# A two-role attention kernel on eight cores: the last two tiles, the projection and the start of the convolution rearranged

## Chip, cores and metric

The kernel runs on eight cores of one Trainium2 chip. Each core works for itself; there is no exchange between them. The metric is the device time of the slowest core in microseconds (us), as the median of several runs.

## What is computed

`x` is (2, 384, 96, 96), all float32. First an attention of two kinds, whose outputs are concatenated over channels, then a convolution on its result, with normalisations and residuals (cut to what matters):

```python
def _lofi(x, Wl_q, Wl_kv, Wl_proj, bl_proj):       # 6 heads of 32, keys from 2x2 means: 2304 keys, 9216 queries
    q = (x.reshape(Bx, N, C) @ Wl_q).reshape(Bx, N, L_HEADS, HEAD_DIM).transpose(0, 2, 1, 3)
    xp = x.reshape(Bx, Hx // WS, WS, Wx // WS, WS, C).mean(axis=(2, 4))
    ...
    attn = jax.nn.softmax(jnp.einsum('bhnd,bhmd->bhnm', q, k) * SCALE, axis=-1)
    out = jnp.einsum('bhnm,bhmd->bhnd', attn, v)
    ...
    return out @ Wl_proj + bl_proj
...
    x = x + _L0_conv_ref(_gn(x), ...)      # the two attentions, concatenated over channels
    x = x + _L1_conv_ref(_gn(x), L1_conv_offset)
    return x
```

`_hifi` is attention in windows of 2x2 pixels for the other 6 heads. With x1 = x + attention(group norm of x), the second half adds to x1 a depthwise 5x5 Gaussian convolution of the group-normalised x1 (8 groups in a core's 96 channels), shifted per block of 8 channels by an offset.

## The kernel before

Per batch element four cores work: two of role LOW (even cores) and two of role HIGH (odd cores); every core yields 96 of the output channels. A LOW core computes the whole attention of the 6 low heads, projects it to its own 96 channels, adds `x_mine`, and convolves. HIGH cores do the windows, then run the same projection and convolution.

The LOW attention has 36 tiles (head t // 6, chunk t % 6 of 1536 queries). A tile has 18 key blocks (`kb`) of 128 keys, 54 score units of 128x512 (`scores`, L1245), 9 pairs of key blocks. ScalarE takes the exponential of each unit into `probs`, a ring of 14 slots; TensorE multiplies it with v (`weigh`, L1260, one pair behind) and meanwhile searches the maxima of the next tile (L1241), which VectorE reduces. The denominators: POOL joins the two blocks of a pair by a DMA that adds (`join`, L1401) and sums pairs into `prob_sum` (L1424); in pair 5 of the next tile `fold` (L1290) takes `prob_sum` through a matmul with ones, ScalarE moves it (`move_sum`), VectorE transposes, inverts, transposes back, and POOL multiplies (`divide`, L1426) into the single buffer `o_norm`. SyncE stores that (`save_o`, L1138) to `attention_out` in DRAM. In tile 35 POOL takes only pairs 0 to 3 and TensorE sums blocks 8 to 17 itself (`sum_last`, L1280).

Each engine's instructions run in program order, and a wait holds all behind it. SyncE's list at the end of the tiles is written out by hand: `load_att(c)` (L1153) brings 192 rows of a chunk from DRAM into freed slots of `probs` as one transfer, and the chunk with tile 35's rows comes in three.

The projection (L1336) is 18 units, a chunk c and a group j of 32 channels, chunk by chunk: two k-steps of four matmuls. VectorE adds a unit to `xb` (which holds `x_mine` plus bias) in two instructions (L1549) and takes statistics (L1553). SyncE and ScalarE store x1 to DRAM in pieces, and when all of it is stored, SyncE loads it as 4 images of 24 channels with y on the partitions (L1613, L1615). VectorE and TensorE compute the group scales, VectorE normalises each image (L1702), TensorE does two passes for each of 12 blocks of 8 channels (`first` L1641, `second` L1652), ScalarE copies between them (L1681), VectorE adds (L1710), SyncE stores.

## Time and profile before

| | us |
|---|---|
| median of 3 runs | 1650.27 (1647.87 to 1657.78) |
| the profiled execution | 1647.02 |
| its span on the slowest core, core 0 | 1645.2 |
| cores 2, 4, 6 (LOW) | 1641.8, 1642.2, 1641.1 |
| cores 1, 3, 5, 7 (HIGH) | 578.2, 576.9, 570.1, 576.5 |
| busy on core 0: PE, DVE, ACT, POOL | 1497.0, 1396.9, 1196.8, 1366.3 |

All times in a row count from the start of the span. PE is TensorE, PEld its weight loads, DVE VectorE, ACT ScalarE, POOL GpSimd, SP SyncE; a q behind a name is that engine's sequencer issuing a DMA. In brackets or behind a bar stands how long the engine was idle ahead of the instruction and what ended that. A matmul of float32 leaves two records, so x8 is four matmuls. PEclk is the granted TensorE clock, 1.00 for 2.4 GHz and 0.50 for 1.2 GHz.

### The profile page before, as it was taken

The numbers are of one execution on the slowest core, as the hardware profiler recorded it, in microseconds if no ns is written. First come the engines' busy times: TensorE is split into PE (matmuls) and PEld (weight loads), VectorE is DVE, ScalarE is ACT, GpSimd is POOL, SyncE is SP. The second block draws the span as 40 slices with busy tenths as digits, with TensorE's granted clock in tenths as the row PEclk, the third lists the DMA queues.
The fourth block names the chain that finished last, engine by engine and source line by source line (L and its number), as shares of the span: only waits on it lengthen the run. The fifth ranks groups of instructions, "written<-read, shape, count | busy, mean of one in ns | idle before, by whom it ended". The sixth has DMA issues, their size and how long they took to land. (4 is left out here: it accounts for less than half of the span.)

```text
span 1645.2 us, 53254 instructions; the slowest of 8 cores (570.1 to 1645.2 us)
## 1 busy us (share of the span) xinstructions
PE 1497.0 (91%) x23474; PEld 772.5 (47%) x23474; DVE 1396.9 (85%) x1494; ACT 1196.8 (73%) x2187; POOL 1366.3 (83%) x670
## 2 busy tenths in 40 slices
PE   0288698999999999999999999999999999999958
PEld 0144343454644444544445654545554554443318
DVE  7778787999999999998999999999998989997244
ACT  2378275788888888887888888888888878888602
POOL 3467246899999999999999999999999999999600
PEclk9999898999999999999999999999999999999979
DMA  9857397889899999999989999999989999988875
GB/s 299 266 168 227 102 218 150 170 181 191 183 189 196 189 189 190 188 204 184 186 182 184 205 188 189 191 188 185 203 178 189 184 187 189 191 182 178 195 205 132
DMA packets 115128, 312.47 MB, mean 190 GB/s; under 512 B 53994, under 2 KB 66890, under 8 KB 113770
## 3 DMA queue, kind: packets, MB, share of 16 engines
q0 software_dynamic: 40896, 223.36, 68.4%
q1 hardware_dynamic: 72354, 82.98, 17.8%
q8 instruction: 185, 3.03, 0.7%
...
## 5 line engine op out<-in xcount | busy, mean ns | idle before, releaser
L1488 DVE TENSOR_REDUCE part_max<-max_ps 128x1 f32<-128x1024 f32 x945 | 1117.9, 1217 | 108.9 <-PE max_ps L1241 101.3
L1351 ACT ACTIVATE probs<-score_ps 128x512 f32<-128x512 f32 x1944 | 1045.0, 598 | 215.5 <-PE score_ps L1256 214.7
L1424 POOL TENSOR_TENSOR prob_sum<-prob_sum,probs 128x1536 f32<-128x1536 f32 x247 | 952.4, 3856 | 13.8 <-DMA probs<-probs 8.0
L1256 PE MATMUL score_ps<-q_ring,k_ring 98*32 98x512 f16 x7776 | 667.3, 382 | 16.5 <-DMA q_ring<-maxima 15.5
L1241 PE MATMUL max_ps<-k_ring,q_ring 96*32 96x512 f16 (+1 forms) x8400 | 590.4, 360 | 15.1 <-PEq L1773 9.2
L1267 PE MATMUL out_ps<-probs,v_ring 128*32 128x384 f32 x5184 | 543.0, 488 | 0.1
L1256 PEld LDWEIGHTS score_ps<-q_ring,k_ring 98*32 98x32 f16 x7776 | 232.1, 96 | 318.1 <-issue 117.3
L1405 POOL DMA_DIRECT2D probs<-probs x284 | 313.3, 1144 | 53.0 <-PE out_ps L1267 49.8
L1241 PEld LDWEIGHTS max_ps<-k_ring,q_ring 96*32 96x32 f16 x8400 | 248.1, 97 | 232.3 <-issue 69.3
L1267 PEld LDWEIGHTS out_ps<-probs,v_ring 128*32 128x32 f32 x5184 | 174.9, 111 | 107.2 <-issue 3.6
L1424 POOL TENSOR_TENSOR prob_sum<-probs 128x1536 f32<-128x1536 f32 x36 | 127.6, 3545 | 18.5 <-issue 18.4
L1432 POOL TENSOR_TENSOR o_norm<-out_sb,recip 128x384 f32<-128x384 f32 x36 | 53.7, 1493 | 12.5 <-DMA attention_out<-o_norm 12.5
L863 POOL TENSOR_TENSOR pool<-lxn 128x384 f32<-128x384 f32 x18 | 28.6, 1587 | 41.4 <-DVE pl L881 21.7
L863 POOL TENSOR_TENSOR pool<-pool,lxn 128x384 f32<-128x384 f32 x36 | 51.8, 1438 | 2.8
L1366 ACT ACTIVATE sum_sb<-score_ps 128x384 f32<-128x384 f32 x35 | 17.2, 491 | 50.7 <-PE score_ps L1276 50.7
L264 PE MATMUL g_ps<-mean_sq,to_g 128*32 128x2 f32 x6 | 0.5, 192 | 58.7 <-DVE mean_sq L219 58.7
L760 PE MATMUL lring_ps<-lxh,wh 128*128 128x512 f16 (+2 forms) x126 | 34.1, 365 | 14.6 <-DVE lxl L876 14.6
L211 DVE BATCH_NORM_STATS2 gn_stats<-pieces 128x6 f32<-128x512 f32 x54 | 32.7, 678 | 8.0 <-DMA pieces<-x 7.9
L876 DVE TENSOR_TENSOR lxl<-lxn,lxh 128x1536 f16<-128x1536 f32 x18 | 37.7, 2102 | 1.7 <-ACT lxh L825 1.7
L1462 DVE STREAM_TRANSPOSE sum_t<-sum_sb 128x384 f32<-128x384 f32 x36 | 20.5, 570 | 19.2 <-ACT sum_sb L1366 10.5
L1473 DVE STREAM_TRANSPOSE recip<-recip_t 128x384 f32<-128x384 f32 x36 | 20.5, 569 | 17.2 <-ACT recip_t L1377 17.2
L1276 PE MATMUL score_ps<-prob_sum,ones 128*32 128x384 f32 x280 | 30.1, 498 | 5.0 <-POOL prob_sum L1424 5.0
...
## 6 DMA issues: line engine op xcount, KB each, us to landing
probs<-probs POOLq DMA_DIRECT2D x284, 768.0 KB, 7.7
x_ring<-x SPq DMA_DIRECT2D x18, 768.0 KB, 7.1
...
attention_out<-o_norm SPq DMA_DIRECT2D x36, 192.0 KB
...
```

The source lines that it names most:

```text
L211: nc.vector.bn_stats(stats[:, ct, at:at + 6], pieces[:, n % BUFS, i * STAT:(i + 1) * STAT])\
L760: last = nc.tensor.matmul(ring_ps[row:row + rows, bank, 0:width], (wh, wl)[a][:, ct, col + first:col + first + rows], src[b][:, ct, at:at ...
L863: nc.gpsimd.tensor_tensor(pool4[:, ct, :], first, view[:, i], ALU.add).then_inc(summed, 1)
L876: nc.vector.tensor_tensor(xl[:, s % 2, ct, :], xn[:, ct, :], xh[:, s % 2, ct, :], ALU.subtract).then_inc(xl_done, 1)
L1241: last = nc.tensor.matmul(max_ps[strip * D:(strip + 1) * D, b, to:to + n], q_ring[0:3 * D, t % SLOTS, col:col + D], k_ring[0:3 * D, t // C ...
L1256: last = nc.tensor.matmul(score_ps[strip * D:(strip + 1) * D, n % SCORE_BANKS, :], k_ring[0:3 * D + 2, t // CHUNKS % 2, col:col + D], q_ri ...
L1267: last = nc.tensor.matmul(out_ps[quarter * D:(quarter + 1) * D, 0:QUARTER], v_ring[:, t // CHUNKS % 2, kb * D:(kb + 1) * D], slot(t, kb)[: ...
L1351: nc.scalar.activation(probs[:, kb % RING, at:at + BANK], score_ps[:, n % SCORE_BANKS, :], ACT.Exp, scale=SCALE).then_inc(drained, 1)
L1405: pool.dma_start(slot(t, 2 * pair), slot(t, 2 * pair + 1), accum_op=ALU.add).then_inc(paired[turn % 3], 16)
L1424: nc.gpsimd.tensor_tensor(whole, first, slot(t, 2 * pair), ALU.add).then_inc(adds_done, 1)
L1432: nc.gpsimd.tensor_tensor(o_norm[:, :], out_sb[:, t % 2, :], recip[:, :], ALU.mult).then_inc(o_ready, 1)
L1488: nc.vector.tensor_reduce(out, src, AX.X, ALU.max).then_inc(last_read if ends_tile(g) else max_read, 1)
```

## The change

- Tile 35 has no joins and no sums on POOL: TensorE sums all its 18 key blocks. Its probabilities use slots 0 to 5 only, so that the other slots are free for attention rows. `fold(34)` moves from pair 5 to pair 7 of tile 35.
- Tiles 34 and 35 are not stored. Their `o_norm` (now two buffers) has another order of columns, and chunks 4 and 5 take their last 32 input rows from it by one matmul with a block-diagonal weight `w_last`. Attention rows are loaded in twelve pieces, the first three in tiles 32 to 34 into a new buffer `early`.
- The projection goes by groups: the three units of chunk 0 run inside tile 35 (pairs 0, 1, 2, behind the second score unit), then chunks 1 to 5 of group 0, of group 1, of group 2. Statistics of group 0 suffice for the scales of image 0, whose load follows chunk by chunk.
- ScalarE normalises the images and adds the bias to `xb`, one piece a tile in tiles 2 to 19. The convolution is emitted in the same block, without the barrier before it.

```diff
+    xc_first, xc_second = images_in(early, 0, 1), images_in(prob_sum, 0, 1)
+    xn, res, xc_rest = images_in(spent, 0, 2), images_in(spent, 2 * IMAGE, N), images_in(spent, (2 + N) * IMAGE, N - 2)
+    mid = early[0:S, IMAGE:IMAGE + 2 * CP * S].rearrange("p (a c x) -> p a c x", a=2, c=CP)
+    def xc(n):
+        return (xc_first[:, 0], xc_second[:, 0])[n] if n < 2 else xc_rest[:, n - 2, :, :]
...
+    def first_image(sp, c):
+        if c == 0:
+            sp.wait_ge(proj_done, GROUPS)
+        sp.wait_ge(x1_in[c], 16)
+        at = slice(c * S // len(x1_in), (c + 1) * S // len(x1_in))
+        sp.dma_start(xc_first[at, 0, :, :], image(x1_dram, 0)[at]).then_inc(c_in[0], 16)
+    def next_image(sp, n):
+        if n < N - 1:
+            sp.wait_ge(x1_rest[n - 1], 16 * len(x1_in))
+        sp.dma_start(xc(n), image(x1_dram, n)).then_inc(c_in[n], 16)
...
+        pe.wait_ge(added, 13)
+        first(0)
+        pe.wait_ge(added, 15)
+        first(1)
+        group_sums(pe, 1)
+        second(0)
+        first(2)
+        pe.wait_ge(sums_read, 2)
+        second(1)
+        spread(pe, 1)
+        second(2)
+        first(3)
+        for m in range(POS, N * POS):
+            if m + 1 < N * POS:
+                first(m + 1)
+            second(m)
...
+        take_root(0)
+        normalise(0)
+        for m in range(N * POS):
+            if m == 2:
+                take_root(1)
+            if m == POS:
+                normalise(1)
+            if m % POS == 1 and POS < m < N * POS - POS:
+                normalise(m // POS + 1)
+            act.wait_ge(first_done, m + 1)
+            if m >= 2:
+                act.wait_ge(second_done, m - 1)
+            nc.scalar.copy(mid[:, m % 2, :, :].rearrange("s (h c) t -> s h (c t)", h=2),
+                           mid_ps[0:S, m % 2, :, 0:BC * S]).then_inc(mid_done, 1)
...
+        squares(dve, 1)
+        chain(dve, 1, 0)
+        chain(dve, 1, 1)
+        finish(0, 0)
+        chain(dve, 1, 2)
+        for n in range(N):
+            for j in range(n == 0, POS):
+                finish(n, j)
...
-    LAST_ADDED = 4
     JOINED = PAIRS - 1
+    LATE_FROM = TILES - 2
+    LAST_RING = 6
...
-    PROJ_BANKS = MAX_BANKS - 1
-    KEPT = 2 * LAST_ADDED
-    HOME = [8, 4, 10, 6, 12, 0]
+    PROJ_BANKS = 6
+    EARLY = {(0, 0): 0, (0, 1): 1, (1, 0): 2}
+    HOME = {(1, 1): 6, (2, 0): 7, (2, 1): 8, (3, 0): 9, (3, 1): 10, (4, 0): 11, (4, 1): 12, (5, 0): 13, (5, 1): 3}
+    PROJECT_AT = {0: 0, 1: 1, 2: 2}
+    FOLD_BEFORE_LAST, MOVE_BEFORE_LAST, SPREAD_BEFORE_LAST = 7, 45, 51
+    SUMS_AFTER, SPREAD_GROUPS_AFTER = 9, 12
+    CHAIN_AFTER = (9, 10, 12)
+    PROJECTED = [(0, j) for j in range(GROUPS)] + [(c, j) for j in range(GROUPS) for c in range(1, CHUNKS)]
...
+            return probs[:, (KB * t + kb) % RING if t < TILES - 1 else kb % LAST_RING, :]
+        def quarter_of(t, part, i):
+            if t < LATE_FROM:
+                return part[:, i * QUARTER:(i + 1) * QUARTER]
...
+            return part.rearrange("p (a s n) -> p s a n", a=4, s=4)[:, i]
...
+            return (2, 3, 2)[u] if u < GROUPS else 1 + u % PROJ_BANKS
...
+            def load_att(c, kt):
+                n = att_rows(c, kt)
+                sp.dma_start(home(c, kt)[0:n], att_dram[kt * MINE:kt * MINE + n, c * QT:(c + 1) * QT]).then_inc(att_in[c], 16)
+            def rows_through(t):
+                for i in (t - 1, t):
+                    sp.wait_ge(o_saved[i % 2], saves_through(i))
...
+                    if t == TILES - 4:
+                        rows_through(TILES // 2 - 1)
+                        load_att(0, 0)
+                    if t == TILES - 3:
+                        load_att(1, 0)
+                    if t == TILES - 2:
+                        rows_through(TILES - CHUNKS)
+                        load_att(0, 1)
+                rows_through(TILES - 3)
+                for pair, rows_next in ((5, ((1, 1), (2, 0))), (6, ((2, 1), (3, 0))), (7, ((3, 1), (4, 0)))):
+                    sp.wait_ge(adds_done, adds_through(LATE_FROM, pair))
+                    for c, kt in rows_next:
+                        load_att(c, kt)
+                sp.wait_ge(adds_done, adds_through(LATE_FROM, 8))
+                sp.wait_ge(kept_used[0], 1)
+                load_att(4, 1)
+                load_att(5, 0)
+                sp.wait_ge(kept_used[1], 16)
+                load_att(5, 1)
+            def save_x1(u):
+                c, j = PROJECTED[u]
+                sp.wait_ge(added, u + 1)
+                sp.dma_start(x1_rows(c, j), xb[:, c, j, :]).then_inc(x1_in[c] if j == 0 else x1_rest[j - 1], 16)
+            for u in range(GROUPS):
+                save_x1(u)
             for c in range(CHUNKS):
-                sp.wait_ge(added, GROUPS * (c + 1))
-                for strip in range(0, STRIPS, 2):
-                    sp.dma_start(rows(x1_dram, c, strip), xb[strip * D:(strip + 1) * D, c, :, :]).then_inc(x1_saved, 16)
+                conv.first_image(sp, c)
+            for u in range(GROUPS + CHUNKS - 1, len(PROJECTED)):
+                save_x1(u)
+                if PROJECTED[u] == (CHUNKS - 1, 1):
+                    conv.next_image(sp, 1)
+            for n in (2, 3):
+                conv.next_image(sp, n)
+            conv.sync(sp)
...
+                if t == TILES - 1:
+                    sum_kept(t, kb)
...
+            def sum_kept(t, kb):
+                first = KB - 1 if t == LATE_FROM else 0
+                ins = sum_quarters(t, late_sums(t), slot(t, kb), kb == first, t == TILES - 1 and kb == KB - 1)
+                ins.then_inc(kept_used[t - LATE_FROM], 1)
+            def fold_before_last(t):
+                sum_kept(t, KB - 1)
+                pe.wait_ge(adds_done, (PAIRS - 1) * (t + 1))
+                sum_quarters(t, late_sums(t), prob_sum[:, t % 2, :], False, True).then_inc(late_summed, 1)
+            def project(u):
+                c, j = PROJECTED[u]
+                bank = proj_bank(u)
+                if j == 0:
+                    pe.wait_ge(att_in[c], 16 * KT)
+                if u == GROUPS - 1:
+                    pe.wait_ge(added, 1)
+                if u >= GROUPS + 3:
+                    pe.wait_ge(added, max(u - PROJ_BANKS + 1, GROUPS))
+                for kt in range(KT):
+                    n = att_rows(c, kt)
+                    att = home(c, kt)[0:n].rearrange("p (a wy wx) -> p a wy wx", a=4, wx=IMW // 2)
+                    for strip in range(STRIPS):
+                        last = nc.tensor.matmul(banks[strip * D:(strip + 1) * D, bank, 0:SPAN], w_out_sb[0:n, kt, j * D:(j + 1) * D],
+                                                att[:, :, ROWS * strip:ROWS * (strip + 1), :], start=kt == 0, stop=kt == KT - 1 and c < CHUNKS - 2)
+                if c >= CHUNKS - 2:
+                    if j == 0:
+                        pe.wait_ge(w_last_in, 16 * STRIPS)
+                        pe.wait_ge(last_ready[c % 2], 16 * STRIPS)
+                    last = nc.tensor.matmul(banks[:, bank, 0:SPAN], w_last[:, j, :], o_norm[:, c % 2, :], start=False, stop=True)
+                last.then_inc(proj_done, 1)
...
-                        if t > 0 and pair == FOLD_PAIR:
+                        if 0 < t <= LATE_FROM and pair == FOLD_PAIR:
...
+                            if t == TILES - 1 and i == 1:
+                                if pair in PROJECT_AT:
+                                    project(PROJECT_AT[pair])
+                                if pair == FOLD_BEFORE_LAST:
+                                    fold_before_last(LATE_FROM)
...
+            for u in range(GROUPS, len(PROJECTED)):
+                project(u)
+                if u == SUMS_AFTER:
+                    conv.group_sums(pe, 0)
+                if u == SPREAD_GROUPS_AFTER:
+                    conv.spread(pe, 0)
+            conv.tensor(pe)
...
+                if t == TILES - 1 and u // PER_KB >= LAST_RING:
+                    if u % PER_KB == 0:
+                        act.wait_ge(kept_used[1], u // PER_KB - LAST_RING + 1)
...
+            def add_bias(n):
+                c, j = n // GROUPS, n % GROUPS
+                if n == 0:
+                    act.wait_ge(x_in, 16 * STRIPS * (CHUNKS + GROUPS))
+                nc.scalar.activation(xb[:, c, j, :], xb[:, c, j, :], ACT.Identity, bias=bias[:, j:j + 1]).then_inc(biased, 1)
...
+                        if u == BIAS_AFTER and 0 <= t - BIAS_TILE < CHUNKS * GROUPS:
+                            add_bias(t - BIAS_TILE)
...
+            for u in range(GROUPS, GROUPS + CHUNKS - 1):
+                c, j = PROJECTED[u]
+                act.wait_ge(added, u + 1)
+                act.dma_start(x1_rows(c, j), xb[:, c, j, :]).then_inc(x1_in[c], 16)
+            conv.scalar(act)
...
-                if t > 0:
-                    pool.wait_ge(o_saved, 16 * t)
-                nc.gpsimd.tensor_tensor(o_norm[:, :], out_sb[:, t % 2, :], recip[:, :], ALU.mult).then_inc(o_ready, 1)
+                if t > 1:
+                    pool.wait_ge(o_saved[t % 2], saves_through(t - 2))
+                nc.gpsimd.tensor_tensor(o_norm[:, t % 2, :], out_sb[:, t % 2, :], recip[:, :], ALU.mult)\
+                  .then_inc(*((o_ready, 1) if t < LATE_FROM else (last_ready[t % 2], 16 * STRIPS)))
...
-                    for pair in range(pairs_added(t)):
-                        if pair < JOINED:
+                    for pair in range(PAIRS):
+                        if pair < JOINED and t < TILES - 1:
                             join(t, pair)
-                        if pair > JOIN_LEAD:
+                        if pair > JOIN_LEAD and t < TILES - 1:
                             add(t, pair - JOIN_LEAD)
                         if pair < JOIN_LEAD and t > 0:
                             add(t - 1, PAIRS - JOIN_LEAD + pair)
                         if pair == DIVIDE_PAIR and t > 0:
                             divide(t - 1)
-                for pair in range(LAST_ADDED - JOIN_LEAD, LAST_ADDED):
-                    add(TILES - 1, pair)
-                divide(TILES - 2)
...
+            def add_x(u):
+                c, j = PROJECTED[u]
+                if u == 0:
+                    dve.wait_ge(biased, CHUNKS * GROUPS)
+                dve.wait_ge(proj_done, u + 1)
+                view = xb[:, c, j, :].rearrange("p (wy dy wx dx) -> p dy dx wy wx", dy=2, dx=2, wx=IMW // 2)
+                got = banks[:, proj_bank(u), 0:SPAN].rearrange("p (dy dx wy wx) -> p dy dx wy wx", dy=2, dx=2, wx=IMW // 2)
+                for dy in range(2):
+                    ins = nc.vector.tensor_tensor(view[:, dy], got[:, dy], view[:, dy], ALU.add)
+                ins.then_inc(added, 1)
+                dve.wait_ge(added, u + 1)
+                nc.vector.bn_stats(stats[:, j, c, :], xb[:, c, j, :]).then_inc(stat_done, 1)
...
+            for u in range(GROUPS, len(PROJECTED)):
+                add_x(u)
+                for part, after in enumerate(CHAIN_AFTER):
+                    if u == after:
+                        conv.chain(dve, 0, part)
+                if PROJECTED[u][0] == CHUNKS - 1:
+                    aggregate(PROJECTED[u][1])
+                    if PROJECTED[u][1] == 0:
+                        conv.squares(dve, 0)
+            conv.vector(dve)
```

## Rows read from the trace of the kernel before

**Rows 1.** Head of the page: the span and the range over the cores.
```profile
span 1645.2 us, 53254 instructions; the slowest of 8 cores (570.1 to 1645.2 us)
```
**Rows 2.** Stretches: length, busy time (instructions) per engine, PEclk, DMA share, GB/s.
```profile
1400.00:1440.00 40.00, 39.12 (x672) 18.61 (x668) 36.37 (x38) 32.55 (x62) 38.69 (x19) 1.00 0.93 189
...
1520.00:1522.00 2.00, 1.92 (x32) 0.51 (x24) 2.00 (x1) 2.00 (x5) 2.00 (x1) 1.00 0.97 206
...
1526.00:1528.00 2.00, 2.00 (x32) 0.57 (x24) 2.00 (x1) 2.00 (x5) 2.00 (x2) 1.00 0.00 0
1578.00:1584.00 6.00, 5.87 (x40) 1.88 (x44) 1.08 (x4) 0.00 (x0) 0.00 (x0) 0.51 0.34 109
```
**Rows 3.** Timeline, start of tile 35: start, duration, engine, line, what, [idle before].
```profile
1515.57 1.45 PE L1256 MATMUL score_ps<-q_ring,k_ring 98*32 98x512 f16 x12 [2.79 <-DMA q_ring<-maxima]
...
1517.32 1.01 POOL L1432 TENSOR_TENSOR o_norm<-out_sb,recip 128x384 f32<-128x384 f32 x1
...
1518.35 0.58 SPq L1142 DMA_DIRECT2D attention_out<-o_norm  x1
...
1536.41 1.51 PE L1276 MATMUL score_ps<-prob_sum,ones 128*32 128x384 f32 x8 [3.45 <-POOL prob_sum L1424]
```
**Rows 4.** Timeline, PE in the second half of tile 35.
```profile
1541.85 0.82 PE L1276 MATMUL max_ps<-probs,ones 128*32 128x384 f32 x8
...
1543.14 0.82 PE L1267 MATMUL out_ps<-probs,v_ring 128*32 128x384 f32 x8
```
**Rows 5.** Timeline behind tile 35: projection and the last inverse.
```profile
1557.37 15.65 PE L1336 MATMUL max_ps<-probs,w_out_sb 96*32 96x384 f32 x192
...
1559.58 0.58 DVE L1473 STREAM_TRANSPOSE recip<-recip_t 128x384 f32<-128x384 f32 x1 [0.59 <-ACT recip_t L1377]
...
1578.13 10.79 PE L1336 MATMUL max_ps<-probs,w_out_sb 96*32 96x384 f32 x96 [5.11 <-DMA probs<-attention_out]
```
**Rows 6.** The chain of work that ended last: start, duration, what.
```profile
1605.54 5.41 PE mid_ps L1641 x32
...
1612.49 1.36 PE mid_ps L1641 x16
...
1641.09 0.95 DVE res L1710
```
**Rows 7.** DMA issues of 1518 to 1519.5 and 1581 to 1583: KB, us to landing.
```profile
probs<-probs POOLq DMA_DIRECT2D x1, 768.0 KB, 7.5
...
probs<-attention_out SPq DMA_DIRECT2D x1, 192.0 KB, 2.8
```
**Rows 8.** Groups of instructions: busy, mean ns, idle before.
```profile
L1549 DVE TENSOR_TENSOR xb<-max_ps,xb 128x192 f32<-128x192 f32 x36 | 11.0, 349 | 11.9 <-PE max_ps L1336 11.7
...
L1553 DVE BATCH_NORM_STATS2 x_bn<-xb 128x6 f32<-128x384 f32 x18 | 8.8, 546 | 0.0
...
L817 ACT ACTIVATE lxn<-x_ring,shift,mean_rstd 128x768 f32<-128x768 f32 x30 | 31.1, 1091 | 1.2 <-DVE lxl L876 1.2
```
**Rows 9.** By line: L1397 (landing), L1613 (landing), L1615 (issue ns), L1619 (landing).
```profile
DMA to landing us min/median/max: 2.8/7.2/12.6
...
DMA to landing us min/median/max: 9.5/9.5/9.5
...
L1615 SPq DMA_DIRECT2D xc<-x x3: 3740/4647/5210, 1594.5 to 1604.5; - x3
...
out<-res SPq DMA_DIRECT2D x3, 864.0 KB, 5.3
```
**Rows 10.** Line L1358 with its waiters (none listed); of L1366, who waited.
```profile
L1358 ACT ACTIVATE out_sb<-out_ps x36: 491/491/510, 257.3 to 1556.3; 128x384 f32<-128x384 f32 x36
...
who waited for it (us, times):
busy tenths in 40 slices 0000000000000000000000000000000000000000
...
  PEld score_ps L1256: 9.2, 35
```

511 lines of the change are left out of this document (243 added, 268 removed).

## Prediction

> **What bounds the kernel now.** I read the spans of the cores first: the slowest takes 1645.2 us, the quickest 570.1 us [rows 1]. The quick ones are the odd cores with the window role; only the low role's program counts. Between 300 and 1500 us TensorE is the full engine; a 40 us window of it shows PE 39.12, POOL 38.69 and a DMA share of 0.93 [rows 2]. The change touches this stretch only with work on ScalarE (busy 32.55 of 40) and three loads. Everything else lies behind 1500 us, so I read the timeline there.
>
> Tile 35 begins at 1515.57, when its maxima have come back from DRAM; PE was idle 2.79 us before. It stops again for 3.45 us at 1536.41 for POOL's last sum of tile 34 [rows 3]. From there each key block costs PE a sum and three scores in 1.29 us (1541.85 to 1543.14), half each, and a weighing, which has the records of a sum: 1.94 us a block, without a gap [rows 4]. The projection starts at 1557.37, runs 12 units (a chunk and a channel group, 16 records) in 15.65 us, waits 5.11 us for rows of tile 34 that went to DRAM and back, and does the last six units [rows 5]. The convolution starts at 1605.54 [rows 6]. I call the projection's start behind tile 35 T; T = 1557.4 before, and 48.1 us lie between T and the convolution. That one is a chain of PE alone, 1.36 us a block of 16 records, 24 blocks, with the sums taken over 3.16 us before the span's end (1645.2 - 1642.04) [rows 6].
>
> **Tile 35, part by part.** Removed: tile 35's joins and sums on POOL, the fold in pair 5 with its 3.45 us wait, VectorE's bias. Added to PE: sums of key blocks 0 to 7, and three projection units of 1.29 us (15.65/12). After the first two scores PE has left in tile 35: 52 scores at 0.217 (three in 0.65) = 11.3; 20 weighings, 18 sums and two fold steps, 40 x 0.645 = 25.8; three units = 3.9. Together 41.0 us at full clock. The fold's later place (pair 7) costs no wait: POOL's last sum of tile 34 was there at 1536.4 and now has two joins fewer ahead of it, while PE reaches pair 7 after 1550.
>
> The new wait is in front of all this. project(0) stands behind the second score of tile 35, so PE reaches it at 1515.57 + 0.86 (two scores at half clock) = 1516.4. It needs att_in[0], whose second load SyncE issues only after save_o(33), and that waits for divide(33): POOL makes it at 1517.32, the save is issued at 1518.35 for 0.58 [rows 3]. So the load is issued at 1518.9 at the earliest. Behind PE's wait are queued the rest of tile 35's scores, ScalarE's exponentials on them and VectorE's first addition. How long 576 KB take has no row: from below a 192 KB load on a quiet queue lands in 2.8 us, and 384 KB more at the 206 GB/s of 1520 to 1522 take 1.9 us, so 4.7 us, 1523.6; from above, the join of 768 KB issued at 1518.26 lands in 7.5 us, and with the 192 KB save in front 10 us, 1529 [rows 7]. The DMA engines are 0.97 busy from 1520 to 1522 and idle from 1526 [rows 2]; the join is nearest in size and has to be shared with: 7 us, 1526. PE so idles 9.6 us. Behind the 5.11 us of idle time PEclk is 0.51 (1.2 GHz) from 1578 to 1584 [rows 2], which lost 2.9 us. Behind the 2.79 us the three scores take 1.45 us in place of 0.65 and full clock is back a few us later [rows 3]. I take 2.2 us (1.3 to 2.9). T = 1526.0 + 41.0 + 2.2 = 1569.2, 11.8 us later than before.
>
> **The projection.** Left are 15 units, 19.35 us. Chunks 4 and 5 take their last 32 rows from o_norm in SBUF by one more matmul of 128x384 in each of six units. Its price has no row at 128x128; four concurrent ones of 32 columns take 0.645 us, and the convolution's 96x96x96 ones take 0.17 each for 96 columns, four times that is 0.68. Bounds 0.32 and 1.3, I take 0.645: 3.9 us. PE is through at T + 23.2. Nothing of it waits: the last rows of tile 35 are in o_norm at about T + 4 (turned back by 1560.16, which is T + 2.8 [rows 5], and a division of 1.01 [rows 3]), and PE wants them at T + 6.5. VectorE starts at T + 2.8: 15 times two additions of 0.349 and statistics of 0.546 = 18.7 [rows 8], three aggregations 0.8, and the chain of group 0, an estimate of 3 us for 16 small instructions; T + 25.3 at the earliest. It and PE end together; with PE's two small group matmuls the first convolution block starts at T + 24.0. That is 24.1 us saved against 48.1.
>
> **Image 0** must be there: chunk 5 of group 0 is added at T + 8.4, its save lands 3 to 7 us later, the small load another 3 [rows 7, 9], T + 18; VectorE has scales at T + 18.5; ScalarE's normalisation is two instructions of 96x1152; 128x768 with bias and scale take 1.09 [rows 8], so between 1.1 and 1.6, I take 1.4 each, 2.8 in all. T + 21.3, hidden.
>
> **The convolution.** Four blocks (first 0, 1, second 0, first 2), second 1, second 2, and the two small matmuls: 6 x 1.36 + 0.8 = 9.0, T + 33.0. Image 1's scales come out of VectorE at T + 31.4, its normalisation ends at T + 34.2: 1.2 us of PE idle. The 18 blocks left take 24.5: T + 58.7, 59.0 with ScalarE's copy behind image 2's normalisation. Now image 2. SyncE issues image 1 when group 1's saves have landed (T + 17.6 added, 3.5 to land, T + 21), and the five saves of group 2 stand behind it in the same queue. An image issued behind another holds SyncE for 4.65 us (median), so the saves go out from T + 26 to T + 28.5 and land at T + 31.5; then image 2 is issued. The first image of before lands in 9.5 us; a store of the same size in 5.3 us [rows 9]. The load of the same form is nearer, but it had three others beside it: 8.5 us, T + 40. It is wanted at T + 36.3, and PE then starts second(4) at T + 43.6 instead of T + 39.9: 3.7 us, with 2.0 us of half clock behind it. The last block ends at T + 59.0 + 3.7 + 2.0 = T + 64.7, and 0.98 (last addition) and 3.16 more make the span: T + 68.8 = 1638.0.
>
> The rule that bears on this term, told apart from the sum: the Trainium skill, "DMA: Bandwidth & Descriptors", section "Anatomy of one DMA — SWDGE (gpsimd) path", gives a DMA 2.0 us and its bytes at 436 GB/s. By that page an image of 884,736 bytes would take 4.0 us and be at T + 35.5, in time, and the sum would lose its 5.7 us. The same page of the Trainium skill, section "Specifications", says that transfers in pieces under 512 B miss the line rate, which speaks against loads whose rows are 384 B; the trace's 9.5 us for such an image agrees with that rather than with 4.0 [rows 9].
>
> **Costed at nothing.** Eighteen bias instructions on ScalarE, one a tile in tiles 2 to 19, about 0.6 us: ScalarE's copy out_sb of 0.49 us sits in the same stream once a tile, and nobody is shown to wait for it [rows 10], and ScalarE has 7 us of slack in 40 [rows 2]. Without that cover it costs its length. Three loads of 576 KB in tiles 32 to 34 behind save_o: the DMA share of 0.93 leaves room for 2.8 us of 40 and each needs some 2.5; the save of tile 32's turn leaves 18 us before the next maxima. Nine small DMAs at the start stand ahead of move_max(1); at about the 0.32 us that an issue takes at least they are 3 us of SyncE, which has most of tile 0 for them. Saves alternating between two o_norm buffers: no wait to remove before the end.
>
> **Sum.** T later 11.8, projection to convolution shorter by 24.1, convolution and end longer (68.8 - 24.0 = 44.8 against 1645.2 - 1605.54 = 39.7) by 5.1: -7.2 us. Against the profiled run's 1647.02 us that is 1639.8; that run is 3.25 us under the median of 1650.27, so the median comes to 1643 us.
>
> **Rivals.**
> Forecast (0.55): 9.6 us at project(0) and a late image 2; 1643, own range 1636 to 1650.
> A, transfers faster than I take them (0.25): the load lands at 1523 (-3) and, at the store's 5.3 us, image 2 is at T + 36.8, hidden but for 0.5 us (-5.2): 1635; with less half clock too (-1.5 to -3) 1632. The DMA engines idle from 1526 speak for it, the 9.5 us against. The Trainium skill's fit named above would lead here as well.
> B, round trips slower (0.14): ScalarE's saves landed in 7.2 us at the median and 12.6 at most [rows 9]. At 12.6 and 9.5, image 0 is at T + 30.5 and PE waits 9 us; 1652.
> C, the other side (0.06): the bias instructions stall the score banks. It needs 0.4 us of PE each (7.2/18) to undo the gain, 1.3 us each to be over 1% slower, 1667. PE's weight loads waiting 9.2 us on 35 sum_sb copies, 0.26 each, speak for a little; the out_sb row against [rows 10].
>
> Less than 1% either way is about what a measurement cannot tell from no change: 1634 to 1667. Faster takes the better half of A and a tail of the forecast, 0.23; slower the worst of C, 0.04; the rest 0.73. The range joins A's and B's ends: 1630 to 1653.
>
> **What would show it.** project(0)'s matmul behind an idle time of 7 to 12 us for DMA early<-attention_out; no wait for POOL in tile 35; the 15 units without a DMA wait; last scores to first conv block 24 us; ScalarE's xn waiting for DMA on image 2. No PE idle at project(0) would make it wrong by 10 us; idle in tiles 2 to 19 that rows of before lack would point to C.

## The result, and the profile after

Runs of the changed kernel: 1668.64 us median (1660.68 to 1738.75, 4 runs); the kernel before beside them 1649.07 us. The ratio is 1.0095, 95% interval 1.0059 to 1.0132. The forecast was 1643 us, inside 1630 to 1653: the time went the other way and left the range. The profiled execution took 1660.68 us. Some executions of any of these kernels, such as the one of 1738.75 us, are slower as a whole with a lower granted clock on the cores of one die; the ratios here and below leave them out, the medians do not.

The page's head and two stretches, with the columns of [rows 2]:

```profile
span 1658.9 us, 53431 instructions; the slowest of 8 cores (597.3 to 1658.9 us)
...
1400.00:1440.00 40.00, 40.00 (x688) 23.70 (x684) 37.20 (x39) 33.43 (x64) 38.83 (x19) 1.00 0.93 189
...
1600.00:1604.00 4.00, 4.00 (x45) 3.58 (x45) 2.29 (x9) 1.61 (x3) 0.00 (x0) 1.00 0.28 96
```

The long stretch is that of before [rows 2]; the HIGH cores are some 25 us longer and still 1050 us short of the end. The loss lies behind 1500. Timeline of TensorE, POOL and SyncE there (start, duration, [idle before]), with two stretches of it:

```profile
1513.80 0.62 PE L1575 MATMUL banks<-q_ring,k_ring 98*32 98x512 f16 x8
1518.72 1.70 POOL L1801 TENSOR_TENSOR o_norm<-out_sb,recip 128x384 f32<-128x384 f32 x1
1520.45 0.56 SPq L1440 DMA_DIRECT2D attention_out<-o_norm  x1
1521.11 0.42 SPq L1460 DMA_DIRECT2D early<-attention_out  x1
...
1520.00:1522.00 2.00, 0.00 (x0) 0.00 (x0) 0.00 (x0) 0.00 (x0) 2.00 (x3) 0.50 0.26 48
1522.00:1528.00 6.00, 0.00 (x0) 0.00 (x0) 0.00 (x0) 0.00 (x0) 5.86 (x2) 0.50 0.99 214
...
1531.04 2.79 PE L1627 MATMUL banks<-early,w_out_sb 96*32 96x384 f32 x16 [16.62 <-DMA early<-attention_out]
...
1574.28 0.81 PE L1627 MATMUL banks<-early,w_out_sb 96*32 96x384 f32 x8
...
1580.52 1.63 PE L1627 MATMUL banks<-probs,w_out_sb 96*32 96x384 f32 x16
1582.08 0.91 PE L1633 MATMUL banks<-o_norm,w_last 128*128 128x384 f32 x2
1582.92 0.85 PE L1627 MATMUL banks<-early,w_out_sb 96*32 96x384 f32 x8
...
1600.49 2.88 PE L1035 MATMUL banks<-taps,probs 96*96 96x96 f32 x32
1616.79 4.82 PE L1035 MATMUL banks<-taps,probs 96*96 96x96 f32 x32 [7.14 <-ACT probs L1095]
1633.29 2.88 PE L1046 MATMUL banks<-taps,early 96*96 96x96 f32 x16 [8.95 <-ACT early L1111]
```

T is 1574.28; in front of it PE stood 16.62 us at project(0). While it stood, the DMA engines were at first a quarter busy (0.26, 48 GB/s, around the save), then full for 6 us (0.99, 214 GB/s): the load of 576 KB runs beside a join of 768 KB that POOL issues at 1519.66. From the first convolution block (T + 26.2) to the end it takes 58.4 us, of which 16.1 are two waits, for the normalised images 1 and 2. Who was late shows on SyncE and ScalarE, same view (`probs<-x x2` are images 2 and 3, `prob_sum<-x` is image 1):

```profile
1577.70 6.51 ACTq L1765 DMA_DIRECT2D x<-xb  x5
...
1597.64 2.59 ACT L1095 ACTIVATE probs<-early,conv_norm 96x1152 f32<-96x1152 f32 x2 [9.30 <-DMA early<-x]
...
1578.17 16.57 SPq L1003 DMA_DIRECT2D early<-x  x6
1594.79 4.43 SPq L1520 DMA_DIRECT2D x<-xb  x5
1608.14 0.31 SPq L1008 DMA_DIRECT2D prob_sum<-x  x1
1608.50 5.90 SPq L1520 DMA_DIRECT2D x<-xb  x5
1623.46 2.44 SPq L1008 DMA_DIRECT2D probs<-x  x2
```

ScalarE had issued group 0's last save by 1584.2; SyncE stood in image 0's six loads, each behind a save's landing, until 1594.7 (T + 20.5). Group 1's five saves went out only then and had landed at 1608.1, 13.3 us after the first was issued; group 2's took 15.0 us (1608.50 to 1623.46). The chain of work that ended last has these as its longest pieces:

```profile
1521.11 9.89 DMA early<-attention_out
...
1598.10 10.02 DMA x<-xb
...
1612.86 10.58 DMA x<-xb
1623.46 6.43 DMA probs<-x
```

While only the saves run the DMA engines are far from full: a share of 0.28, 96 GB/s (1600 to 1604). 0.28 of 16 engines is 4.5. A stretch of the kernel before in which SyncE saves x1, and its row of DMA issues (KB, median us to landing), beside that of the changed kernel:

```profile
1582.00:1586.00 4.00, 4.00 (x44) 1.42 (x40) 1.50 (x5) 0.00 (x0) 0.00 (x0) 0.76 0.80 236
...
x<-xb SPq DMA_DIRECT2D x12, 144.0 KB, 2.8
```

Before, a save takes one strip: 32 channels are its slowest dimension. The changed kernel's takes four strips at once, `"c (s n) -> s c n"`, and its slowest dimension has the size 4. That gave the theory: **the saves are slow because their shape puts them on 4 DMA engines.** Its rivals: many transfers are slow whatever their shape; or SyncE's order alone delays them. One row of before seems to speak against the theory: ScalarE's saves there also take one strip each and landed in 7.2 us at the median [rows 9]. But the slow ones were issued between 1562 and 1577, when the engines were full (a share of 0.90 to 1.04); those from 1586 on landed in 3.2 us.

The account of the 13.7 us of span (1658.9 against 1645.2): T later by 16.9, T to the convolution shorter by 21.9 (26.2 against 48.1), the rest longer by 18.7 (58.4 against 39.7).

### The profile page after: what moved, and what is told of

Read it like the earlier page. It is cut to its first block, busy times and chain, and to the rows that moved or that the text cites. A ratio compares the mean times of both kernels' runs of the same rounds, so it can differ in the third digit from the quotient of the medians.

```text
span 1658.9 us, 53431 instructions; the slowest of 8 cores (597.3 to 1658.9 us)
## 1 busy us (share of the span) xinstructions
PE 1504.3 (91%) x23546; PEld 785.9 (47%) x23546; DVE 1375.4 (83%) x1501; ACT 1216.5 (73%) x2214; POOL 1351.4 (81%) x663
## 3 DMA queue, kind: packets, MB, share of 16 engines
q1 hardware_dynamic: 72990, 83.03, 17.6%
## 4 chain that ended last, share of the span: by engine, by line
PE 30%; POOL 29%; DMA 22%; issue 3%; DVE 2%; SPq 1%; ACT 0%; POOLq 0%; DVEq 0%; ACTq 0%
POOL prob_sum L1793 27%; DMA probs<-probs 16%; PE banks L1575 9%; PE banks L1586 9%; PE banks L1560 8%; DMA maxima<-max_split 2%; POOL probs L1774 2%; PE banks L1627 1%; PE banks L1595 1%; DMA q_ring<-maxima 1%; DVE part_max L1857 1%; DMA x<-xb 1%; SPq L1430 1%; PE banks L1046 1%; DMA early<-attention_out 1%
## 5 line engine op out<-in xcount | busy, mean ns | idle before, releaser
L1703 ACT ACTIVATE probs<-banks 128x512 f32<-128x512 f32 x1944 | 1047.2, 599 | 223.2 <-PE banks L1575 221.7
L1857 DVE TENSOR_REDUCE part_max<-banks 128x1 f32<-128x1024 f32 x945 | 1117.8, 1217 | 107.4 <-PE banks L1560 100.3
L1575 PE MATMUL banks<-q_ring,k_ring 98*32 98x512 f16 x7776 | 667.2, 381 | 10.0 <-DMA q_ring<-maxima 9.2
L1560 PE MATMUL banks<-k_ring,q_ring 96*32 96x512 f16 (+1 forms) x8400 | 591.8, 360 | 15.0 <-PEq L1969 9.1
L1586 PE MATMUL banks<-probs,v_ring 128*32 128x384 f32 x5184 | 543.3, 487 | 0.0
L1575 PEld LDWEIGHTS banks<-q_ring,k_ring 98*32 98x32 f16 x7776 | 235.3, 96 | 303.8 <-issue 126.0
L1560 PEld LDWEIGHTS banks<-k_ring,q_ring 96*32 96x32 f16 x8400 | 251.6, 97 | 228.8 <-issue 68.2
L1586 PEld LDWEIGHTS banks<-probs,v_ring 128*32 128x32 f32 x5184 | 176.9, 111 | 106.2 <-issue 2.7
L1718 ACT ACTIVATE sum_sb<-banks 128x384 f32<-128x384 f32 x34 | 16.7, 492 | 48.4 <-PE banks L1595 48.4
L1595 PE MATMUL banks<-probs,ones 128*32 128x384 f32 x424 | 44.1, 485 | 0.0
L1829 DVE STREAM_TRANSPOSE sum_t<-sum_sb 128x384 f32<-128x384 f32 x36 | 20.5, 570 | 24.3 <-ACT sum_sb L1727 23.9
L876 DVE TENSOR_TENSOR lxl<-lxn,lxh 128x1536 f16<-128x1536 f32 x18 | 37.4, 2084 | 1.1 <-ACT lxh L825 1.1
```

Of the source, the lines that this page charges most:

```text
L876: nc.vector.tensor_tensor(xl[:, s % 2, ct, :], xn[:, ct, :], xh[:, s % 2, ct, :], ALU.subtract).then_inc(xl_done, 1)
L1560: last = nc.tensor.matmul(max_ps[strip * D:(strip + 1) * D, b, to:to + n], q_ring[0:3 * D, t % SLOTS, col:col + D], k_ring[0:3 * D, t // C ...
L1575: last = nc.tensor.matmul(score_ps[strip * D:(strip + 1) * D, n % SCORE_BANKS, :], k_ring[0:3 * D + 2, t // CHUNKS % 2, col:col + D], q_ri ...
L1586: last = nc.tensor.matmul(out_ps[quarter * D:(quarter + 1) * D, 0:QUARTER], v_ring[:, t // CHUNKS % 2, kb * D:(kb + 1) * D], quarter_of(t, ...
L1595: ins = nc.tensor.matmul(to[quarter * D:(quarter + 1) * D, :], ones[:, :], quarter_of(t, part, quarter), start=first, stop=last)
L1703: nc.scalar.activation(slot(t, u // PER_KB)[:, at:at + BANK], score_ps[:, n % SCORE_BANKS, :], ACT.Exp, scale=SCALE).then_inc(drained, 1)
```

## The experiments

Profiles are of the slowest core unless said; lengths are counted from T, because T itself moves between cores and chips (1554.5 to 1574.4 in the two runs of late_batch). The numbers of core 0 of all runs, worked out from the timelines (wait = idle in front of project(0); image 1 and image 2 = when SyncE issues that image's load):

```
                    ratio to before        wait   image 1  image 2  conv. to end  T to end
changed kernel      1.0095 (1.0059-1.0132) 16.6   T+33.9   T+49.2   58.4          84.6
after_again         1.0105 (1.0077-1.0132) 16.4   T+33.8   T+49.1   58.4          84.8
late_proj           0.9990 (0.9969-1.0011)  -     T+34.2   T+49.6   58.0          84.8
batch               1.0011 (0.9981-1.0041) 16.7   T+26.3   T+35.2   43.2          69.8
late_batch          0.9928 (0.9895-0.9962)  1.8   T+25.6   T+35.0   45.2          71.4
halves              one run, 1688.71 us    16.8   T+46.7   T+71.3   77.6         107.2
save4               1.0063 (1.0041-1.0086) 14.9   T+33.2   T+48.3   58.4          84.6
strips              1.0070 (1.0045-1.0095) 17.1   T+30.8   T+46.0   55.3          81.6
act1                1.0077 (1.0044-1.0109) 16.5   T+31.6   T+46.8   52.3          81.7
act_strips          1.0059 (1.0039-1.0079) 16.9   T+29.9   T+45.4   54.5          80.7
act_strips1         1.0055 (1.0030-1.0080) 13.9   T+27.8   T+43.2   53.5          79.8
lb_nobias           0.9948 (0.9923-0.9974)  -     T+25.9   T+35.3   45.3          71.6
lb_vecnorm          0.9894 (0.9857-0.9931)  1.6   T+26.6   T+35.8   39.4          66.1
lb_order            0.9898 (0.9860-0.9936)  1.5   T+26.8   T+35.1   42.9          69.4
late_batch_again    0.9925 (0.9896-0.9953)  1.8   T+26.3   T+35.6   45.5          71.9
lb_vec_order        0.9895 (0.9864-0.9927)  -     T+26.7   T+34.5   38.9          65.2
lb_vec_order_late5  0.9900 (0.9862-0.9938)  -     T+26.8   T+34.8   38.9          65.5
```

**late_proj**, the three early units four pairs later:

```diff
-    PROJECT_AT = {0: 0, 1: 1, 2: 2}
+    PROJECT_AT = {4: 0, 5: 1, 6: 2}
```

> The changed kernel with the three projection units of chunk 0 in pairs 4, 5, 6 of tile 35 instead of 0, 1, 2; nothing else differs. Theory 1 (two separate costs: the wait at project(0), 16.6 us with half clock behind it, and late saves of groups 1 and 2): TensorE meets no wait for early<-attention_out, the projection behind tile 35 starts 17 to 19 us earlier than 1574.3, and the whole is 14 to 19 us faster than the changed kernel, about level with the kernel before (ratio 0.99 to 1.00); the two waits for images stay at 7 and 9 us. Rival (the loads of tile 34's and 35's time are the limit, project(0) only shows it first): another wait for attention rows appears at the start of the remaining units, and less than 6 us are gained.

Measured: 1648.76 us, even with before. On this core no wait is left at project(0) (up to 2.1 us on the others), but one for the maxima at the start of tile 35 is there again, as in the kernel before; those for the images are as they were. Timeline of PE:

```profile
1522.43 1.47 PE L1575 MATMUL banks<-q_ring,k_ring 98*32 98x512 f16 x12 [2.46 <-DMA q_ring<-maxima]
...
1609.76 4.93 PE L1035 MATMUL banks<-taps,probs 96*96 96x96 f32 x32 [6.86 <-ACT probs L1095]
1625.91 2.88 PE L1046 MATMUL banks<-taps,early 96*96 96x96 f32 x16 [8.50 <-ACT early L1111]
```

The ratio falls by 1.05 points, some 17 us, with an uncertainty of about 7 from the two intervals. The traces say 14: from the last search of maxima in tile 34 (L1560) to T it takes 61.3 to 63.7 us on the four LOW cores, against 75.8 to 77.5. That is short of the 17 to 19 us that I had expected, because 2 to 4 us of waiting remain, for the maxima on cores 0 and 2 and at project(0) on cores 4 and 6. Nothing behind the wait absorbs it.

**batch**, the saves of groups 1 and 2 strip by strip, several chunks in each:

```diff
+            for j in range(1, GROUPS):
+                for c0, c1 in ((1, 4), (4, 6)):
+                    sp.wait_ge(added, PROJECTED.index((c1 - 1, j)) + 1)
+                    for strip in range(STRIPS):
+                        dst = x1_dram[j * D:(j + 1) * D, :].rearrange("d (k s n) -> s d k n", s=STRIPS, n=SPAN)[strip][:, c0:c1, :]
+                        sp.dma_start(dst, xb[strip * D:(strip + 1) * D, c0:c1, j, :])
```

> The changed kernel with the saves of groups 1 and 2 of x1 issued as four strips of 32 partitions, chunks 1 to 3 and 4 to 5 together (8 DMAs a group), instead of one DMA per unit whose slowest dimension on the DRAM side is the 4 strips. Theory 1 (such a save runs on four of the sixteen DMA engines, 5 of them 10 us): each group's last saves land 3 us after their issue, image 1 is issued 5 to 7 us earlier, TensorE's waits for images 1 and 2 fall from 7.1 and 9.0 us to 0 to 4 each; 9 to 15 us faster than the changed kernel. Rival (landing is a fixed round trip or HBM's write time): the waits stay within 2 us of what they are and the time too.

**late_batch**, both edits:

> Both edits, late_proj and batch. Theory 1 (costs on one path behind each other, so they add): 25 to 33 us faster than the changed kernel, ratio to the kernel before 0.98 to 0.99, span near 1630. Rival (they hide each other): no faster than the better of the two single ones by more than 4 us.

Measured: 1655.18 us (batch) and 1635.11 us (late_batch). In batch PE's waits on core 0 are 1.35 us for image 1 and 1.93 for image 2, where the changed kernel has 7.14 and 8.95. Against the changed kernel's ratio of 1.0095 each edit alone is worth 1.05 and 0.84 points, the two together 1.67: nearly their sum, some 27 us, and the intervals of late_batch and the changed kernel do not touch. Timeline and a stretch of late_batch in which it saves:

```profile
1530.23 1.76 PE L1634 MATMUL banks<-early,w_out_sb 96*32 96x384 f32 x16 [1.80 <-DMA early<-attention_out]
1595.41 2.96 PE L1035 MATMUL banks<-taps,probs 96*96 96x96 f32 x32 [1.35 <-ACT probs L1095]
1603.78 2.88 PE L1046 MATMUL banks<-taps,early 96*96 96x96 f32 x16 [2.69 <-ACT early L1111]
...
1581.00:1584.00 3.00, 3.00 (x30) 0.74 (x26) 1.83 (x5) 2.43 (x2) 0.00 (x0) 1.00 0.79 253
```

The same bytes in the same rows of 1536 bytes now move at 253 GB/s, a share of 0.79, and group 2 is in DRAM 9.0 us after its first issue instead of 15.0.

**halves**, each save of groups 1 and 2 as two DMAs of two strips, the slowest dimension 2:

```diff
-                sp.dma_start(x1_rows(c, j), xb[:, c, j, :])
+                for half in range(2):
+                    sp.dma_start(x1_rows(c, j)[2 * half:2 * half + 2], xb[64 * half:64 * half + 64, c, j, :])
```

> The changed kernel with each save of groups 1 and 2 cut into two DMAs of two strips (the slowest dimension on the DRAM side is 2 in place of 4), so DMAs half as large and twice as many. Theory 1 (the slowest dimension sets how many DMA engines serve a transfer): two engines in place of four, the saves of a group take 18 to 21 us instead of 10, image 1 is issued 8 to 10 us later, 15 to 20 us slower than the changed kernel. Rival (size or queue position sets the landing): the same time as the changed kernel within 4 us, or less.

Measured: 1688.71 us, one run, some 20 us above the changed kernel's median; T to the end is 107.2 to 108.0 us on the four LOW cores, against 84.6 to 85.4. Group 1's saves took 22.6 us from first issue to landing, group 2's 24.3, more than the 18 to 21 that I had expected. Waits, and a stretch in which only these saves run:

```profile
1634.89 5.20 PE L1035 MATMUL banks<-taps,probs 96*96 96x96 f32 x32 [11.87 <-ACT probs L1095]
1660.31 2.87 PE L1046 MATMUL banks<-taps,early 96*96 96x96 f32 x16 [17.50 <-ACT early L1111]
...
1615.00:1620.00 5.00, 5.00 (x36) 5.00 (x37) 2.86 (x13) 0.87 (x3) 0.00 (x0) 0.58 0.13 50
```

The share is 0.13, two engines of 16, and 50 GB/s, half of the 96 with four. So the rate goes with the slowest dimension: 2, 4 and 32 give 50, 96 and 253 GB/s. (The DMAs of the last are larger too; the next run parts that.) The rule of the Trainium skill, "DMA: Bandwidth & Descriptors", section "Why a DMA increments its semaphore by 16 and not by 1": a transfer uses the largest number of engines up to 16 that divides the slowest dimension of both its sides. By that rule these are 2, 4 and 16 engines; the shares of 0.13 and 0.28 agree.

**strips**, four DMAs of one strip for each save of groups 1 and 2, not batched, parts the engines from the number of DMAs:

```diff
-                        sp.dma_start(x1_rows(c, j), xb[:, c, j, :])
+                    for strip in range(STRIPS):
+                        sp.dma_start(x1_rows(c, j)[strip], xb[strip * D:(strip + 1) * D, c, j, :])
```

> The changed kernel, with each save of groups 1 and 2 made as four DMAs of one strip each, unit by unit, not batched: same bytes in the same 1536-byte rows, but each transfer has 32 channels as its slowest dimension. Theory (the one-DMA saves are slow because they run on 4 DMA engines): moving the bytes is no longer the limit, SyncE's issuing is: 20 issues of some 0.47 us for a group instead of 5 of 0.9, 9.4 us, then 2 to 3 us to land. Image 1 is issued 1 to 2 us earlier in its place behind T than the 33.9 us of the changed kernel, image 2 some 4 us earlier than the 49.2 us; PE's waits become about 5.5 us and 5 to 8 us in place of 7.1 and 9.0, the time some 3 to 6 us less than the changed kernel. Packets of 1536 bytes per us rise from 65 to over 120 while they run. Rival (the limit is the number of DMAs or the DRAM writes, whatever their shape): four times the DMAs land later, both waits grow as they did with halves (11.9 and 17.5 us), and the time rises by 10 us or more.

```profile
1600.99 9.30 SPq L1524 DMA_DIRECT2D x<-xb  x20
1612.69 0.32 SPq L1008 DMA_DIRECT2D prob_sum<-x  x1
1613.05 13.51 SPq L1524 DMA_DIRECT2D x<-xb  x20
1627.80 2.54 SPq L1008 DMA_DIRECT2D probs<-x  x2
...
1600.00:1605.00 5.00, 5.00 (x62) 1.68 (x53) 4.47 (x12) 1.20 (x1) 0.00 (x0) 1.00 0.43 101
```

Four times the DMAs, and they land sooner: 2.4 us after the last issue (1610.29 to 1612.69), against 8.9 in the changed kernel (1599.22 to 1608.14). The rival of the number of DMAs falls. But from first issue to landing group 1 gained only 1.6 us (11.7 against 13.3): now SyncE's issuing is the limit, 20 issues of 48 KB in 9.3 us, which is the 101 GB/s of the stretch. So strips by themselves make the saves land soon after their issue, and it takes batching besides to issue them quickly. T to the end is 80.2 to 81.6 us on the four LOW cores, against 84.6 to 85.4; the ratio, 1.0070, is lower by 0.25 points, inside the intervals.

**save4**, each save of o_norm as four DMAs of 32 rows:

```diff
-                sp.dma_start(head_rows(t), o_norm[:, t % 2, :])
+                for quarter in range(4):
+                    sp.dma_start(head_rows(t)[quarter], o_norm[quarter * D:(quarter + 1) * D, t % 2, :])
```

> The changed kernel, with each save of a tile's normalised output split into its four row blocks, one DMA each, all tiles. In the changed kernel this save runs over few DMA engines: its last packets trickle out until 1528 to 1529, and the load behind it, issued at 1521.1, lands at 1531. Theory (the load is slow because the save in front of it and beside it sits on a quarter of the engines): the load lands some 3 to 5 us earlier, PE's wait in front of the first projection unit falls from 16.6 to 12 or 13.5 us, and the time to 1656 or 1658 in the job's scale where the changed kernel has 1661 (1668 by its median). The waits of 7.1 and 9.0 us in front of image 1 and image 2 stay as they are. Rival (the load is slow by its own 3 KB rows or by the wait for the save's completion): the wait stays within 1 us of 16.6. Second rival: 108 more issues on SyncE put off the maxima's transfers, and tiles 2 to 33 get slower by 0.1 us each.

SyncE on core 0 (first row to second: one save's issue to the load's), and where PE goes on:

```profile
1524.95 1.86 SPq L1441 DMA_DIRECT2D attention_out<-o_norm  x4
1526.91 1.18 SPq L1461 DMA_DIRECT2D early<-attention_out  x1
...
1534.04 2.79 PE L1628 MATMUL banks<-early,w_out_sb 96*32 96x384 f32 x16 [14.91 <-DMA early<-attention_out]
```

The load lands 7.1 us after its issue instead of 9.9, but the four saves hold the queue for 1.3 us more: PE's wait is 14.9 us here, 16.4, 10.9 and 15.3 on the other LOW cores. The landing gained 2.8 us, just under the 3 to 5 that I had expected, and the wait 1.7; most of the wait has another cause. The stretch of 1522 to 1528 above shows the larger part of the load's remaining time: full engines, shared with the join. That is read from the trace; no run took the join away. The ratio's fall from 1.0095 to 1.0063 lies within the intervals.

**after_again, act1, act_strips, act_strips1**: how much of the late images is SyncE's order? act1 issues group 1's saves on ScalarE; act_strips makes ScalarE's saves of group 0 strip by strip; act_strips1 does both.

```diff
         take_root(0)
+        save_group_1()
         normalise(0)
...
-                act.dma_start(x1_rows(c, j), xb[:, c, j, :])
+                for strip in range(STRIPS):
+                    act.dma_start(x1_rows(c, j)[strip], xb[strip * D:(strip + 1) * D, c, j, :])
```

> The changed kernel on the same chip as the three below: ratio to the kernel before 1.006 to 1.013; SyncE in image 0's loads until T + 20.5, group 1's saves landed at T + 33.9, PE's waits 16.6, 7.1 and 9.0 us.

> The changed kernel with group 1's five saves issued by ScalarE behind its first square root instead of by SyncE behind image 0's loads; same shape (4 DMA engines). Theory (a, the place in SyncE's queue): they go out from T + 14 as their units are added, the last at T + 18.5, and land at T + 26 to T + 28; image 1 is issued then, 6 to 8 us earlier than T + 33.9, PE's wait for it falls from 7.1 to 1.4 us; image 2 is issued some 7 us earlier too and PE's wait for it is 6 to 9 us; 1.006 becomes about 1.002, 6 to 8 us less than after_again. Rival (c, their slow landing is all of it, because they share 4 engines with group 0's saves and image 0's loads): they land at T + 32 or later, image 0 lands later too, and PE waits before the first convolution block; the time is within 2 us of after_again or longer.

> The changed kernel with ScalarE's five saves of group 0 made as four DMAs of one strip each (16 engines), all the rest as it was. Theory (b, image 0's loads stand in SyncE's queue because group 0's saves land 10 us after their issue): the last save lands at T + 12 to T + 15 instead of T + 20.5, limited by 20 issues of 0.47 us, SyncE reaches group 1's saves at T + 13 to T + 15, which then follow their additions until T + 19, and image 1 is issued at T + 27 to T + 29; PE's wait for it 1.4 to 2 us, for image 2 as in act1; 5 to 8 us less than after_again. Rival: image 0's loads are late for another reason and SyncE leaves them at T + 20 as before; no change of time.

> Both: ScalarE's saves of group 0 in strips, and group 1's saves (one DMA each) from ScalarE. Theory: (a) and (b) remove the same delay from two sides, so the two together give little beyond either: image 1 issued at T + 25 to T + 28, 6 to 9 us less than after_again, and PE's wait for image 2 stays at 5 to 9 us, since group 2's saves still go out behind image 1 and land slowly on 4 engines. Rival: each delay is one of its own and the gains add, 12 us or more less than after_again.

Timelines of act1 and act_strips, core 0:

```profile
1584.47 8.35 ACTq L1770 DMA_DIRECT2D x<-xb  x5
1597.30 2.58 ACT L1095 ACTIVATE probs<-early,conv_norm 96x1152 f32<-96x1152 f32 x2 [12.63 <-DMA early<-x]
...
1600.03 4.53 PE L1035 MATMUL banks<-taps,probs 96*96 96x96 f32 x32 [3.04 <-ACT probs L1095]
...
1602.21 0.30 SPq L1008 DMA_DIRECT2D prob_sum<-x  x1
```
```profile
1577.03 12.83 SPq L1003 DMA_DIRECT2D early<-x  x6
1589.90 4.33 SPq L1520 DMA_DIRECT2D x<-xb  x5
1602.92 0.31 SPq L1008 DMA_DIRECT2D prob_sum<-x  x1
```

In act1 the saves go out from T + 13.9 (T = 1570.6), 6.6 us sooner, and have landed only 2.3 us sooner, at T + 31.6; beside them image 0 became late and PE waited 3.04 us for it. That is nearer my rival than my theory of a landing at T + 26 to T + 28: the place in the queue alone is worth little while the saves share four engines. In act_strips SyncE leaves image 0's loads at T + 16.8 instead of T + 21.0 (I had expected T + 13 to T + 15), image 1 follows 3.9 us sooner. Together 6.0: image 1's issue adds up (2.2 + 3.9), where I had expected no sum; the ends T + 81.7, 80.7 and 79.8 against 84.8 do not. Still, group 1's saves took 13.0 us from first issue to landing in act_strips and group 2's 15 in all four runs. The ratios of the three, 1.0055 to 1.0077, can't be told from each other. So the larger part of the delay is the shape of the saves; SyncE's place behind image 0's loads, itself made by the same shape, is the smaller.

**lb_nobias**: late_batch with the eighteen bias instructions left out in both roles; the bias is missing from its output.

```diff
-                        if u == BIAS_AFTER and 0 <= t - BIAS_TILE < CHUNKS * GROUPS:
-                            add_bias(t - BIAS_TILE)
```

> The version with late projection units and batched saves, without the eighteen additions of the bias on ScalarE in both roles: the bias is left out of the result. Theory (they hide in ScalarE's slack): 1635 us as with them, within 1.5 us. Rival (the forecast's case C, they stall the score banks): 5 to 11 us less, 1624 to 1630.

Measured 0.9948 beside late_batch's 0.9928 and 0.9925: nothing gained. The waits behind T are as in late_batch. In the changed kernel the line's row is below, and its list of waiters is empty. Case C falls.

```profile
L1738 ACT ACTIVATE xb<-xb,bias x18: 607/617/630, 311.2 to 940.6; 128x384 f32<-128x384 f32 x18
```

**lb_order, lb_vecnorm, lb_vec_order, lb_vec_order_late5**: late_batch with group 2's first strips saved ahead of image 1's load; with images 1 to 3 normalised by VectorE; with both; and with the early units at pairs 5 to 7.

```diff
-            for j in range(1, GROUPS):
+            for j, c0, c1 in ((1, 1, 4), (1, 4, 6), (2, 1, 4)):
...
-                nc.scalar.activation(xn[...], xc(n)[...], ACT.Identity, bias=shift, scale=rstd)
+                v.tensor_scalar(xn[...], xc(n)[...], rstd, shift, ALU.mult, ALU.add)
```

> The version with late projection units and batched saves, with group 2's strips of chunks 1 to 3 saved in front of the load of image 1 instead of behind it. Theory (image 1 has slack, because its normalisation waits for the scales at 1592.8, and image 2 is late by its place in SyncE's queue): image 2 is issued 1.5 to 2.5 us earlier, PE's wait for it falls from 2.7 to under 1 us, image 1's wait of 1.35 us stays or grows by at most 0.5; 1632.5 to 1634. Rival (image 2 is late because the last strips can't go before their additions at T + 25): image 2 is issued within 0.7 us of where it was, and the time stays at 1635.

> The version with late projection units and batched saves, images 1 to 3 normalised by VectorE instead of ScalarE (image 0 stays on ScalarE): this part of the change undone. Theory (which engine normalises hardly matters, because what PE waits for is the scales and the loads): within 2 us of 1635; PE's waits for image 1 of 1.35 us and for image 2 of 2.7 us change by less than 1 us each. Rival (ScalarE's 1.3 us an instruction is on PE's path, and VectorE also holds back its additions meanwhile): if VectorE is quicker at 96x1152, 2 to 4 us less; if its additions are what PE waits for, 3 to 6 us more.

> Late projection units and batched saves once more, beside its variants on the same chip: ratio to the kernel before 0.990 to 0.994.

> Late projection units, batched saves, group 2's first strips saved ahead of image 1's load, and images 1 to 3 normalised by VectorE (0.84 us an instruction in the earlier look, against ScalarE's 1.34). Each alone took a part of the waits for image 1 (1.35 us) and image 2 (2.7 us). Theory: PE waits for neither image, and what it has left is only the first projection unit's 1.5 to 1.8 us on some cores; 2 to 5 us less than late_batch_again. Rival (the waits were hidden by something next in line, the sums' copies or additions): within 1 us of it.

> As the run above, with projection units at key block pairs 5, 6 and 7 instead of 4, 5 and 6. The first unit's load landed 1.5 to 1.8 us after PE came for it with pair 4 on some cores. Theory: one pair later (about 2.7 us) this wait is gone, 1.5 us less than the run above. Rival: the turn of tile 34's sums on VectorE at pair 6 and the fold at pair 7 now collide with the additions, and the time is the same or up to 2 us more.

lb_order moved image 2's issue little (T + 34.4 to 35.7, against T + 35.0 to 37.4 in the two runs of late_batch), nearer the rival: the last strips wait for their additions. VectorE needs 870 ns for what takes ScalarE 1.3 us (2.59 for two). With it PE waits 0.49 us for image 1 where it waited 1.35, and the convolution takes 39.1 to 40.8 us to the end on the four LOW cores, with both edits 38.8 to 38.9: that of before was 39.7 [rows 6]. The line of lb_vecnorm (ns min/median/max):

```profile
L1178 DVE TENSOR_SCALAR probs<-probs,conv_norm x4: 868/870/876, 1607.8 to 1616.9; 96x1152 f32<-96x1152 f32 x4
```

PE's only wait of note behind T in lb_vec_order, core 0:

```profile
1596.34 2.96 PE L1035 MATMUL banks<-taps,probs 96*96 96x96 f32 x32 [0.50 <-DVE probs L1178]
```

So my "which engine normalises hardly matters" was wrong: ScalarE's normalisation was on PE's path. Later units remove the last wait at project(0) and change nothing measurable. The four variants are at 0.9894 to 0.9900, about 1% under the kernel before and better than the changed one; the ratios don't tell them from each other, nor surely from late_batch_again (0.9925). What VectorE gains shows in the stretches.

## Why the prediction was wrong, step by step

The working gave a span of 1638.0; it was 1658.9. The 20.9 us between them lie in three places: T 5.1, projection 2.2, convolution 13.6.

- **project(0) waits: right in kind, mis-sized, 16.62 us against 9.6.** PE came 2.0 us sooner (1514.4, not 1516.4), as its 2.79 us wait for maxima [rows 3] was not there: I had carried over a stall of before that need not recur (in late_proj it does, 2.46 us). The save was issued 2.1 us later than the 1518.35 taken from there. The load took 9.9 us from issue where I had 7; the bound of 10 held. The step itself, that the load shares the engines with the join, was right: they were full from 1522 to 1528. The rest of tile 35 came to 43.24 us (1531.04 to 1574.28) against 41.0 + 2.2.
- **No fold wait, no wait in the fifteen units:** right. T + 24.0 for the convolution was T + 26.2: a matmul of w_last costs 0.84 (1582.08 to 1582.92), not 0.645; six make 1.2 us. And a unit in front of one takes 1.56 (1580.52 to 1582.08), not 1.29; six make 1.6. Together that is more than the 2.2, as the group matmuls cost less than the 0.8 I gave them.
- **Image 0 hidden:** right on core 0, narrowly: normalised at T + 25.95 (1597.64 + 2.59), not T + 21.3, and PE's last w_last matmul ended 0.35 us later (1599.74 + 0.84). That was luck: its loads wait for group 0's saves, which have the slow shape too. On core 4 PE stood 0.74 us there.
- **Image 1 issued at T + 21: the step that failed.** "when group 1's saves have landed (T + 17.6 added, 3.5 to land, T + 21)" passed over two things. They stand in SyncE's queue behind image 0's loads, which end at T + 20.5; and they land 8.9 us after the last issue, not 3.5. Image 1 was issued at T + 33.9. Of the 12.9 us, 8.3 go with the shape (late_batch issues it at T + 25.6); in the other 4.6 SyncE still leaves image 0's loads only at T + 20.0. I had taken landings of transfers of another shape [rows 7, 9], and didn't ask how the new access pattern would be spread.
- **Image 2 issued at T + 31.5:** the same, T + 49.2, since group 2's five saves take 15.0 us behind image 1. Images 1 and 2 themselves landed in 5.9 and 6.4 us, better than my 8.5; so case A's premise on images was partly true and didn't matter. The fit of the Trainium skill, "DMA: Bandwidth & Descriptors", section "Anatomy of one DMA — SWDGE (gpsimd) path", gave 4.0 us: these landings do not agree with it. With the saves on all engines (late_batch) the convolution takes 45.2 us to the end, against 44.8 in the working: what failed in the convolution's 13.6 us is the landing of the saves alone.
- **Case B** had the right kind, slow round trips, in a place (image 0) where they stayed all but hidden, and a price too small. That gives the sign: with 13.6 us in the convolution, 5.1 at T and 2.2 in the projection, the gain of 7.2 turns to a loss of 13.7.
- **Bias, doubled o_norm, loads in tiles 32 to 34, small DMAs at the start at nothing:** the bias is shown (lb_nobias); for the others the stretch of 1400 to 1440 shows no loss, and no run took them apart.

What stays open: why save_o(33) came 2 us later than in the profile of before (POOL's first sum of tile 34 already began 2.9 us later, 1503.09 against 1500.16), and how much of the load's time the join costs.
